# Expert dispatch: slot buffers against an inverted routing with gather and scatter-add in memory

### Which function is being tuned?

```python
probs = softmax(x @ router_weight); top_p, top_i = top_k(probs, 2)
top_p = top_p / top_p.sum(-1, keepdims=True)
slot = where(within < cap, sorted_exp * cap + within, dropped)      # layer 0; layer 1 drops none
act = gelu(einsum('ech,ehf->ecf', exp_in, moe_w1))                  # 256 -> 1024
exp_out = einsum('ecf,efh->ech', act, moe_w2)                       # 1024 -> 256
moe = zeros(N, H).at[padded_ids].add(exp_out * padded_probs[:, None])
return hidden_after_attn + moe
```

### What was edited?

There is no table of slots and no table of results any more. In the routing, VectorE builds one-hot matrices of each pair's row and column in the tile order, GpSimd and VectorE multiply the columns by the token number and by the weight (high and low part), and 32 accumulating matmuls turn them into lists by place: which token to fetch, where to put its result, its weight. The stages ahead store the normed rows (z) and the residual (acc) to memory. In the expert stages GpSimd gathers each tile's rows (fetch, one indirect transfer for 128 rows), the result is multiplied by its weight, and GpSimd scatter-adds it into acc (store); pads go to spare rows, which are cleared at the end of the first cross-attention. Each scatter-add waits until that of the tile before has landed. The second cross-attention loads X from acc, and the finish is one transfer from acc to the output. Beside that, the weights of the first two experts are loaded during the projection stage, and those of expert 0 split during the routing; half of the low parts of the weights go from GpSimd to VectorE; and ScalarE does each gelu twice, once to the full and once to the high type, in place of VectorE's cast.

```diff
-            def clear(b):
-
-                if not b.looped and b.s < 2:
-                    slots, rows = ((keep.slots0, ROWS0), (keep.slots1, ROWS1))[b.s]
-                    sp.wait_ge(g_const, 3)
-                    sp.dma_start(slots.rearrange("(a p) f -> p a f", p=rows),
-                                 keep.zeros[0:rows, :].unsqueeze(1).to_broadcast(
-                                     [rows, slots.shape[0] // rows, D])).then_inc(keep.zeroed, 16)
-
-            pipeline(sp, [(load_T, 2), (load_N, 1), (store_v, -3), (clear, 0)])
+            pipeline(sp, [(load_T, 2), (load_N, 1), (store_v, -3)])
+            for acc in (keep.acc0, keep.acc1):
+                sp.dma_start(acc[TOKENS:, :].rearrange("(k p) d -> p k d", p=P),
+                             keep.zeros[:, :].unsqueeze(1).to_broadcast([P, SUB0, D])).then_inc(keep.zeroed, 16)
...
+        @block.sync
+        def _(sp):
+            for k in range(2):
+                sp.dma_start(keep.raw[:, k, :], io.w_f0[k]).then_inc(keep.ld_first[k], 16)
+            for x in st_z:
+                sp.sem_inc(x, 16)
+
+            def store_x(b):
+                sp.wait_ge(g_x, done(b.s))
+                sp.dma_start(keep.acc0[0:TOKENS, :].rearrange("(s b) d -> s b d", b=B)[b.s],
+                             X[0:B, b.s, :]).then_inc(st_x, 16)
+
+            def store_z(b):
+                sp.wait_ge(d_z, done(b.s))
+                sp.dma_start(keep.z0.rearrange("(s b) d -> s b d", b=B)[b.s],
+                             z[0:B, b.u, :]).then_inc(st_z[b.u], 16)
...
-                dve.wait_ge(a_z, reuse(b.s))
+                dve.wait_ge(st_z[b.u], b.loaded)
...
+            if not second:
+                for k in range(FC):
+                    c = piece(k)
+                    pool.wait_ge(a_first, k + 1)
+                    pool.tensor_tensor(keep.w_lo[:, 0, c], keep.raw[:, 0, c], keep.w_hi[:, 0, c].bitcast(F32),
+                                       ALU.subtract).then_inc(g_first, 1)
+            pool.wait_ge(d_col, 1)
+            pool.tensor_tensor(told[0:B, :, 0, :].rearrange("p (j s) c -> p j s c", j=2),
+                               of_col[0:B].rearrange("p (j s) c -> p j s c", j=2),
+                               keep.view("token")[0:B].unsqueeze(1).unsqueeze(3).to_broadcast([B, 2, S, COLS_]),
+                               ALU.mult).then_inc(g_tok, 1)
...
+            link(dve.tensor_copy(pairs(place[A]), slot[A]))
+            link(dve.tensor_scalar(row[A], place[A], P - 1, None, ALU.bitwise_and))
+            link(dve.tensor_scalar(column[A], place[A], 7, None, ALU.logical_shift_right))
+            link(dve.tensor_copy(w_hi[A], W2[A]))
+            link(dve.tensor_tensor(w_lo[A], W2[A], w_hi[A].bitcast(F32), ALU.subtract))
+
+            def rows_of(k):
+                js = slice(CW * k, CW * (k + 1))
+                dve.tensor_tensor(of_row[A, js, :], by8(row[A, js], [B, CW, P]),
+                                  keep.view("iota")[A].unsqueeze(1).to_broadcast([B, CW, P]),
+                                  ALU.is_equal).then_inc(d_row, 1)
+
+            wide = [B, 2 * S, COLS_]
+            dve.tensor_tensor(of_col[A], by8(column[A], wide),
+                              keep.view("iota")[A, 0:COLS_].unsqueeze(1).to_broadcast(wide),
+                              ALU.is_equal).then_inc(d_col, 1)
+            rows_of(0)
+            dve.wait_ge(d_col, 1)
+            for k, w in enumerate((w_hi, w_lo)):
+                dve.tensor_tensor(told[A, :, 1 + k, :], of_col[A], by8(w[A].bitcast(F32), wide),
+                                  ALU.mult).then_inc(d_w, 1)
+            for k in range(1, 4):
+                rows_of(k)
+
+            dve.wait_ge(s_i, 1)
+            link(dve.tensor_copy(token[:, :], ps_i[:, 0:COLS_]))
+            link(dve.tensor_scalar(keep.fetch[:, 0:COLS_], token[:, :], -1.0, 0.0, ALU.add, ALU.max))
+            link(dve.scalar_tensor_tensor(out=spare[:, :], in0=token[:, :], scalar=0.0,
+                                          in1=keep.view("dump1" if second else "dump0"),
+                                          op0=ALU.is_equal, op1=ALU.mult))
+            link(dve.scalar_tensor_tensor(out=keep.put[:, 0:COLS_], in0=token[:, :], scalar=-1.0, in1=spare[:, :],
+                                          op0=ALU.add, op1=ALU.add))
+            link(dve.tensor_copy(high[:, :], ps_i[:, COLS_:2 * COLS_]))
+            link(dve.tensor_tensor(keep.share[:, 0:COLS_], high[:, :], ps_i[:, 2 * COLS_:3 * COLS_], ALU.add))
...
+            pe.wait_ge(g_tok, 1)
+            pe.wait_ge(d_w, 2)
+            for k in range(4):
+                pe.wait_ge(d_row, k + 1)
+                for js in range(CW * k, CW * (k + 1)):
+                    mm = pe.matmul(ps_i[:, 0:3 * COLS_], of_row[0:B, js, :],
+                                   told[0:B, js, :, :].rearrange("p k c -> p (k c)"),
+                                   start=(js == 0), stop=(js == 2 * S - 1))
+            mm.then_inc(s_i, 1)
...
-            def load_x(b):
-                sp.wait_ge(scattered, 16 * 2 * S)
-                sp.wait_ge(s_xT, reuse(b.s))
-                sp.dma_start(xs[0:R, b.u, :, :],
-                             slots.rearrange("(t m r) d -> t r m d", m=SUB, r=R)[b.s]).then_inc(ld_x[b.u], 16)
-
-            def store(b):
-                sp.wait_ge(d_y, done(b.s))
-                sp.dma_start(outs.rearrange("(t m r) d -> t r m d", m=SUB, r=R)[b.s],
-                             ys[0:R, b.u, :, :]).then_inc(st_y[b.u], 16)
...
+            def fetch(b):
+                pool.wait_ge(s_xT, reuse(b.s))
+                pool.tensor_copy(at_x[:, b.u, :], keep.fetch[:, columns(b)]).then_inc(g_x, 1)
+                pool.wait_ge(g_x, done(b.s))
+                carry(pool, passed)
+                for m in range(SUB):
                     pool.indirect_dma_start(
-                        slots, bass.IndirectOffsetOnAxis(ap=keep.scat[0:B, j, s:s + 1], axis=0),
-                        keep.Z[0:B, s, :], None, bounds_check=slots.shape[0] - 1,
-                        oob_is_err=False).then_inc(scattered, 16)
+                        xs[0:size(m), b.u, m, :], None, rows_z,
+                        bass.IndirectOffsetOnAxis(ap=at_x[0:size(m), b.u, m:m + 1], axis=0),
+                        bounds_check=TOKENS - 1, oob_is_err=True).then_inc(ld_x[b.u], 16)
+
+            def store(b):
+                stored_two_before(pool, b)
+                pool.tensor_copy(at_y[:, b.u, :], keep.put[:, columns(b)]).then_inc(g_y, 1)
+                pool.wait_ge(g_y, done(b.s))
+                pool.wait_ge(d_y, done(b.s))
+                if b.looped or b.s > 0:
+                    pool.wait_ge(st_y[1 - b.u], SUB * b.plus(-1).loaded)
+                carry(pool, passed)
+                for m in range(SUB):
+                    pool.indirect_dma_start(
+                        acc, bass.IndirectOffsetOnAxis(ap=at_y[0:size(m), b.u, m:m + 1], axis=0),
+                        ys[0:size(m), b.u, m, :], None, bounds_check=acc.shape[0] - 1, oob_is_err=True,
+                        compute_op=ALU.add).then_inc(st_y[b.u], 16)
...
             def low(b):
-                if not b.looped and b.s == 0:
-                    for k in range(FC):
-                        pool.wait_ge(d_w, k + 1)
-                        pool.sem_inc(g_w, 1)
+                if not second and not b.looped and b.s == 0:
+                    pool.sem_inc(g_w, LOW)
                     return
-                pool.wait_ge(ld_w[b.u], b.loaded)
-                pool.wait_ge(s_y, upto(b, TWO_BEFORE))
-                for k in range(FC):
+                for k in range(0, FC, 2):
                     c = piece(k)
                     pool.wait_ge(a_w, upto(b, k))
+                    pool.wait_ge(s_y, upto(b, TWO_BEFORE))
                     pool.tensor_tensor(w_lo[:, b.u, c], raw[:, b.u, c], w_hi[:, b.u, c].bitcast(F32),
                                        ALU.subtract).then_inc(g_w, 1)
 
-            pipeline(pool, [(low, 1)], TILES)
+            pipeline(pool, [(fetch, 2), (store, -1), (low, 1)], TILES, peel=2)
...
-                    act.activation(g[:, f % 2, :], ps_h[f % 2][:, 0:N], ACT.Gelu,
-                                   bias=b1[:, b.u, f:f + 1] if second else 0.0).then_inc(a_g, 1)
+                    act.wait_ge(s_y, upto(b, f - RING))
+                    bias = b1[:, b.u, f:f + 1] if second else 0.0
+                    act.activation(g[:, f % 2, :], ps_h[f % 2][:, 0:N], ACT.Gelu, bias=bias)
+                    act.activation(h_hi[:, f % RING, :], ps_h[f % 2][:, 0:N], ACT.Gelu, bias=bias).then_inc(a_g, 1)
...
+            def low(k):
+                def stage(b):
+                    if not second and not b.looped and b.s == 0:
+                        dve.sem_inc(d_w, 1)
+                        return
+                    c = piece(k)
+                    dve.wait_ge(a_w, upto(b, k))
+                    dve.wait_ge(s_y, upto(b, TWO_BEFORE))
```

(185 more changed lines are left out.)

170 lines of the change are left out of this document (71 added, 99 removed).

### What did one profiled run look like?

How to read it: one execution, slowest core, us unless ns; L and a number is a source line. 1 busy time by engine, 2 the same in 40 slices (tenths; PEclk the granted TensorE clock), 3 DMA queues, 4 the chain that set the end, 5 groups by cost and what they waited for, 6 DMA issues and landing times. The chain is left out here.

```text
span 1089.2 us, 17720 instructions
## 1 busy us (share of the span) xinstructions
PE 772.8 (71%) x5028; PEld 653.0 (60%) x5028; DVE 582.9 (54%) x1445; ACT 381.5 (35%) x937; POOL 506.7 (47%) x575
## 2 busy tenths in 40 slices
PE   5638998398830099999982888791049999999900
PEld 4427887234520089999971667571049999999800
DVE  0626996296751055656642666204117777676623
ACT  1314554144511044444410344330125555554300
POOL 5213442253527345665604675102736565666266
PEclk9768998555865599999995999895569999999955
DMA  5373330400023534333003665002363444533033
GB/s 168 115 276 117 114 103 22 44 0 1 0 89 94 149 105 168 142 131 125 19 26 118 183 194 176 27 2 64 113 228 113 171 162 138 195 118 122 16 95 101
DMA packets 80339, 118.25 MB, mean 109 GB/s; under 512 B 22384, under 2 KB 68587, under 8 KB 77739
## 3 DMA queue, kind: packets, MB, share of 16 engines
q1 hardware_dynamic: 70487, 103.31, 29.5%
q0 software_dynamic: 8192, 12.84, 4.2%
q10 hardware_dynamic: 1620, 1.64, 0.5%
HBM read 91.40 MB, written 26.64 MB: 108 GB/s over the span
## 5 line engine op out<-in xcount | busy, mean ns | idle before, releaser
L1136 POOL TENSOR_TENSOR f_w_lo<-f_raw,f_w_hi 128x512 fp32r<-128x512 f32 x144 | 222.6, 1557 | 177.0 <-ACT f_w_hi L1160 177.0
L1215 DVE CAST f_h_hi<-f_g 128x384 fp32r<-128x384 f32 (+1 forms) x160 | 89.0, 556 | 129.0 <-ACT f_g L1181 128.9
L1287 PE MATMUL f_ps_y<-f_w_hi,f_h_hi 128*128 128x256 f32 (+1 forms) x544 | 153.7, 283 | 4.3 <-DVE f_h_lo L1217 4.3
L1287 PE MATMUL f_ps_y<-f_w_lo,f_h_hi 128*128 128x256 f32 (+1 forms) x544 | 153.1, 281 | 0.0
L1287 PE MATMUL f_ps_y<-f_w_hi,f_h_lo 128*128 128x256 f32 (+1 forms) x544 | 152.9, 281 | 0.0
L1217 DVE TENSOR_TENSOR f_h_lo<-f_g,f_h_hi 128x384 fp32r<-128x384 f32 (+1 forms) x160 | 125.2, 782 | 5.5
L1269 PE MATMUL f_ps_h<-f_x_hi,f_w_hi 128*128 128x384 f32 (+1 forms) x320 | 119.2, 372 | 10.7 <-DVE f_x_lo L1208 10.1
L1269 PE MATMUL f_ps_h<-f_x_lo,f_w_hi 128*128 128x384 f32 (+1 forms) x320 | 115.5, 361 | 0.0
L1269 PE MATMUL f_ps_h<-f_x_hi,f_w_lo 128*128 128x384 f32 (+1 forms) x320 | 115.5, 361 | 0.0
L1287 PEld LDWEIGHTS f_ps_y<-f_w_hi,f_h_hi 128*128 128x128 f32 (+1 forms) x544 | 101.6, 187 | 10.1 <-POOL f_w_lo L1136 4.5
L1287 PEld LDWEIGHTS f_ps_y<-f_w_lo,f_h_hi 128*128 128x128 f32 (+1 forms) x544 | 101.8, 187 | 2.6
(11 more groups left out here) (228 smaller groups left out, 1569.5 us busy)
## 6 DMA issues: line engine op xcount, KB each, us to landing
f_raw<-in_w_f SPq DMA_DIRECT2D x20, 2048.0 KB
ctxT<-in_ctxT SPq DMA_DIRECT2D x16, 361.0 KB, 3.1
e_ctxT<-in_ctxT SPq DMA_DIRECT2D x16, 361.0 KB, 4.3
slots<-zeros SPq DMA_DIRECT2D x1, 4608.0 KB
f_xs<-slots SPq DMA_DIRECT2D x12, 384.0 KB
outs<-f_ys SPq DMA_DIRECT2D x12, 384.0 KB
ctxN<-in_ctx SPq DMA_DIRECT2D x16, 256.0 KB
e_ctxN<-in_ctx SPq DMA_DIRECT2D x16, 256.0 KB
```

The lines of the kernel that those rows point to most:

```text
L1136: pool.tensor_tensor(w_lo[:, b.u, c], raw[:, b.u, c], w_hi[:, b.u, c].bitcast(F32), ALU.subtract).then_inc(g_w, 1)
L1215: dve.tensor_copy(h_hi[:, f % RING, :], g[:, f % 2, :]).then_inc(d_hh, 1)
L1287: mm = pe.matmul(ps_y[b.u][0:R, m * D:(m + 1) * D], l, r, start=(f == 0 and k == 0 and m % 2 == 0), stop=(f == FC - 1 and k == 2), skip_gr ...
```

### What were the times without the change?

| | us |
|---|---|
| median of 3 runs | 1086.3 |
| lowest, highest | 1084.61, 1089.99 |
| span of the profiled execution | 1089.2 |
| busy PE / DVE / ACT / POOL | 772.8 / 582.9 / 381.5 / 506.7 |
| share of 16 DMA engines, q1 (SP) / q0 (GpSimd's indirect) | 29.5% / 4.2% |

### What did the forecast say?

The prediction took TensorE to be idle where the change acts and to bound the expert stages: 1086 - 27 + 13 - 32 - 21 - 27 - 11 = 981 us, between 948 and 1017.

### What happened to the run time?

New time over old: 1.035, so slower.

The changed kernel takes 1125.7 us (median of 4 runs, 1124.07 to 1126.47) against 1087.2 us before: ratio 1.035, with an interval of 1.032 to 1.039. It is slower where 981 us was forecast. The profiled execution has a span of 1122.1 us.

The account below looks back on a forecast made before the run.

Parts of the forecast that it names:

- the expert stages stay bound by TensorE ... I take 0: Expert stages of both layers: TensorE still sets the pace despite changed GpSimd and ScalarE work; difference 0.
- about 13 us back: Projection stage: 4 MB of weights load ahead of small z stores, third norm waits for the first: 13 us lost.
- The rival: Expert tiles each 6 us longer from in-order GpSimd, z stores stalling 20 us: 1110 us; slower given chance 0.03.
- The clearing of the slot tables: At the start, first cross-attention: context loads no longer queue behind 8.6 MB of clearing; about 27 us less.
- The finish: End of kernel: 54 us of gathers become three scatter-adds, one barrier and one 1.6 MB transfer; 27 us less.
- The routings with what follows: Routing to expert start: one-hot work, matmuls and gathers replace scatters; net about 32 us less in layer 0, 21 in layer 1.
- The second cross-attention: Second cross-attention: starts about 3 us earlier, loses gathers and four passes per row block for about 8; 11 in the sum.

### Why was the prediction wrong?

**The outcome and its main cause.** The forecast was 981 us, the kernel took 1125.7. The main cause is in the expert stages, taken to be bound by TensorE as before with a difference of 0: they became 38.5 and 50.8 us longer. GpSimd's stream is in order; the subtractions that make the low parts of the next tile's weights were put behind scatter-adds that wait for the last tile's result, so they ran four in a row, and in 16 of the 20 tiles a VectorE instruction beside them lasted 6.05 to 6.73 us in place of 0.6 to 1.0. TensorE then waited for VectorE, 24 us in layer 0 and 36 of 43 us in layer 1, and its clock fell from 0.99 to 0.91 and 0.90, which made its matmuls 15 and 16 us longer. With those subtractions given to VectorE and all else kept, the kernel took 1024.0 us and the stages 186.3 and 213.9 us.

**The step that failed: "the expert stages stay bound by TensorE ... I take 0".** The work was counted by engine (GpSimd has fewer subtractions, transfers in their place), and by that count there was room. What was not asked is when the subtractions would run, and what VectorE does at that time. The trace of before had the price in it: single VectorE instructions of 1.5 to 1.9 us instead of 0.4 to 1.0, each beside a GpSimd subtraction. That wait of 1 us became one of 5 to 6 us beside a run of four.

**The second miss: "about 13 us back" for the stores of z (the normed rows) in the projection stage, by one wait behind the weights' load.** That wait was there, and 6.3 us long. But the stage grew by 44.6 us, since fourteen norms waited for a store that the SP queue issued only after an X store of a later block. With the two stores swapped in the queue the stage took 50.1 us, 4.0 more than before the change, and the kernel 1085.0 us. The forecast looked for a shortage (4 MB ahead on the queue) and not for a loop: norm, statistics of the next block, X, its store, then the z store, then a later norm.

**The rival had the right place and half of the reason.** The forecast's own strongest counter-case said that GpSimd's in-order stream, with transfers, waits for results and low parts in one, would make each tile 6 us longer and the z stores stall for 20 us, 1110 us in all; a slower kernel was given a chance of 3%. The tiles became 4.5 us longer each. But the stream being late was a small part of it (TensorE waited 7 us for GpSimd's low parts); what the waits in the stream did was to bunch the subtractions, which shut VectorE out. With the same subtractions put ahead of the scatter-adds the kernel took 1054.2 us, and with the scatter-adds, the gathers and their waits all in place, and only the subtractions taken out of the stream, the tiles were as short as before or shorter. Nor was it the doubled gelu, which that last run kept; with one gelu and the cast back on VectorE the kernel took 1121.5 us.

**What held.** The clearing of the slot tables had cost what its waits said: 28.4 us went (27 forecast). The finish lost 31.0 us (27 forecast). The routings with what follows lost 24.3 and 16.0 us (32 and 21 forecast). The 8 and 5 us that are missing are in the routing: of the 7.0 us of the 32 matmuls that invert it 3.7 come after VectorE's last piece of work for them, and one VectorE multiplication lasts 2.9 us (3.3 in layer 1) beside GpSimd's, where the next of the same size takes 1.2 (1.3); in layer 0 the eight subtractions put into the routing also stretch four VectorE instructions, of 0.3 us where nothing runs beside them, to 1.0 to 1.3 us. The second cross-attention gained only 1.3 us of 11. Its first matmul came 2.6 us later after the last expert matmul and not 3 us earlier, since four scatter-adds of 1.6 to 2.1 us issue time and the load of X stand where one store and two gathers stood; the rest of the stage, without its gathers and four passes per block, was only 3.9 us shorter, so these had hardly set its pace.

**With both edits,** the z store issued first and no GpSimd subtraction in the expert stages, the changed kernel takes 981.2 us, 9.7% under the kernel before. That this equals the forecast is luck: the second cross-attention and the routings gained 21 us less than was forecast, while the experts of layer 1 got 15 us shorter than before, the projection stage grew 9 us less and the finish and the start gained 6 us more than forecast.

### What carries over to other kernels?

Where one engine can hold another up, cost the two by when they run, not only by how long. Work that is paced by a producer becomes a run without pauses as soon as something that waits is put ahead of it in the same in-order stream. A store that frees a buffer belongs ahead of everything on its queue that becomes ready later; look for the loop through the queue whenever a ring of two buffers is refilled by it. And before work is put beside another engine because that engine has room, compare in the trace of before the longest time of an instruction there with its shortest at the same size: the spread is what running beside the other costs already.

### What did the runs show of the hardware?

- A VectorE instruction was held up for a whole run of GpSimd instructions: 6.48 us beside four subtractions and a copy (5.78 and 1.41 us), for a cast that takes 0.70 us otherwise. It happened to casts from SBUF and to subtractions with both inputs in SBUF. ScalarE's gelus of 128x500 kept their time (0.59 us in the median, 0.62 at most).
- It was not always so: in the routing, during eight subtractions of 1.3 us in a row, five small VectorE instructions (four of 100x128, one of 100x32) got through one by one, each ending 0.05 to 0.15 us after a subtraction's end and taking 1.0 to 1.3 us. What decides between the two was not tried.
- That GpSimd pays as well is not shown. Its subtractions of 128x512 have records of 1.85 us on average in the changed kernel's expert stages, but in a run these overlap, and one starts every 1.25 us, as in the routing (1.23 us, records of 1.26 to 1.31).
- A scatter-add of 128 rows of 1 KB took 1.55 to 2.1 us to issue in the changed kernel (up to 2.7 with all low parts on VectorE), a gather of as many rows 1.0 to 1.6. A 100-row z store had landed 2.0 us after its issue.
- Giving VectorE 76 more subtractions of 0.68 us made its busy time in the expert stages 48 us shorter, 241 us in place of 289.
